# Integer weight codes in two fp32r products per chunk, scales applied in place in PSUM, pairs of batches, native fp32 scores and PV

### What does this kernel compute?

```python
def _dequant(codes, scales):          # codes 0..15, one scale per 128 rows and column
    w = codes.astype(jnp.float32) - 8.0
    return w * jnp.repeat(scales, GS, axis=0)
...
q = hidden_states @ _dequant(q_codes, q_scales)      # 32 heads of 128
k = hidden_states @ _dequant(k_codes, k_scales)      # 8 heads of 128
v = hidden_states @ _dequant(v_codes, v_scales)
...
q = _rope(q); k = _rope(k)
scores = jnp.einsum('bhqd,bhkd->bhqk', q, k) * scale + mask[None, None]   # causal
attn = jax.nn.softmax(scores, axis=-1)
out = jnp.einsum('bhqk,bhkd->bhqd', attn, v)
return out @ _dequant(o_codes, o_scales)
...
base = xf @ base_W.T ; logits = xf @ gate_W.T        # FFN: 28 experts, top 2, rank 8
h = jnp.einsum('nd,erd->ner', xf, lora_A) * gate_full[..., None] * SCALING
out = base + jnp.einsum('ner,eor->no', h, lora_B)
...
x = x + 0.5 * ffn(layernorm(x)); x = x + attn(layernorm(x)); x = x + 0.5 * ffn(layernorm(x))
```

### Which lines change?

Weights stay integer codes less 8, which one fp32r operand holds, so that each chunk of 128 rows takes two products (code by high, code by low) of 512 columns, two batches at once. The chunks have different scales: after chunk c the sum in PSUM is multiplied in place by scale c over scale c + 1, on ScalarE after chunks 0 and 1 and on VectorE after chunk 2, and the eviction multiplies by the last scale. A unit is one chunk of one task (one of ten blocks K, V, four Q, four O of one pair of batches); four tasks are under way in four PSUM banks, and 20 units stand in each of 64 slots among the scores, transposes and PV products of one item. K and Q come out transposed, so K's transposes go, and V is transposed instead. All scores and PV are native fp32. The output is accumulated transposed and turned back before the second FFN, with the activations, the first FFN's result and the FFN weights kept in DRAM meanwhile. GpSimd normalises the probabilities and converts the codes; dequantisation and the high and low parts of weights, Q, K, V and the probabilities go.

```diff
+def task_table():
+    made = {}
+    for j in range(-1, NPAIR - 1):
+        for k in range(K_, O_):
+            made[10 * j + k] = (k, j + 1)
+        if j >= 1:
+            for k in range(O_, KINDS):
+                made[10 * j + k] = (k, j - 1)
+    last = 10 * (NPAIR - 1)
+    for k in range(4):
+        made[last + 4 + k] = (O_ + k, NPAIR - 2)
+        made[last + 8 + k] = (O_ + k, NPAIR - 1)
+    table, seen = {}, [0, 0, 0, 0]
+    for t in sorted(made):
+        table[t] = (*made[t], t % 4, seen[t % 4])
+        seen[t % 4] += 1
+    return table
+TASKS = task_table()
+TAIL = 10 * (NPAIR - 1) + 8
+def unit_at(pos):
+    c = -pos % 4
+    t = (pos - 3 * c) // 4
+    return (t, c) if t in TASKS and t < TAIL else None
+PIECE_SLOTS = [0, 0, 1, 2, 3, 4, 4, 5, 6, 7]
...
+        def scales_on_dve(t, c):
+            return (t >= TAIL and t % 2 == 1) or (t < TAIL and c == 2)
...
         @block.tensor
+            def unit(t, c):
+                kind, pair, bank, nth = TASKS[t]
+                if c > 0:
+                    pe.wait_ge(scaled[bank], 3 * nth + c)
+                elif nth > 0:
+                    pe.wait_ge(freed[bank], nth)
+                group = pair // PER_G
+                if kind < O_:
+                    if c == 0:
+                        pe.wait_ge(xs_in[pair & 1], 32 * (pair // 2 + 1))
+                    at = (pair & 1) * 2 * DC * TOK + c * TOK
+                    hi, lo = xs[:, at:at + TOK], xs[:, at + DC * TOK:at + (DC + 1) * TOK]
+                else:
+                    if c == 0:
+                        pe.wait_ge(ol_done, 4 * (pair + 1))
+                    hi, lo = (oT[:, pair & 1, part, c * TOK:(c + 1) * TOK] for part in range(2))
+                if c == 0:
+                    pe.wait_ge(conv_done, group * KINDS + kind + 1)
+                at = (group & 1) * GW + kind * PW + c * P
+                code = w[:, at:at + P]
+                pe.matmul(tb[bank], code, hi, start=c == 0, stop=False, skip_group_check=True)
+                pe.matmul(tb[bank], code, lo, start=False, stop=c == 3, skip_group_check=True).then_inc(tb_done[bank], 1)
+            def u(n, k):
+                at = unit_at(20 * n + k)
+                if at is not None:
+                    unit(*at)
...
+            def scores0(n):
+                j, at = n >> 1, (n & 1) * S
+                pe.wait_ge(rope_done, 5 * (j + 1))
+                need(pe, ptc_done[0], n)
+                k = (j & 1) * TOK + at
                 for h in range(REP):
...
+            def scores1(n, half):
+                j, at = n >> 1, (n & 1) * S
+                need(pe, ptc_done[1 + half], n)
+                k = (j & 1) * TOK + at
+                for h in range(2 * half, 2 * half + 2):
+                    mm = pe.matmul(s_ps[:, 512 + h * S:512 + (h + 1) * S], heads(j)[:, h, at + P:at + S], kT[:, k:k + S],
+                                   start=True, stop=True, skip_group_check=True)
+                mm.then_inc(s_done[1 + half], 1)
...
+            def values0(n):
+                j = n >> 1
+                _, _, bank, nth = TASKS[10 * (j - 1) + V_]
+                pe.wait_ge(freed[bank], nth + 1)
+                pe.wait_ge(ptc_done[0], n + 1)
+                need(pe, ol_done, 2 * n)
+                at = (j & 1) * TOK + (n & 1) * S
+                pe.matmul(pv_ps, v[:, at:at + P], pT[:, 0:512], start=True, stop=True, skip_group_check=True).then_inc(pv_done, 1)
+            def values1(n, kc):
+                j = n >> 1
+                pe.wait_ge(ptc_done[1 + kc], n + 1)
+                if kc == 0:
+                    pe.wait_ge(ol_done, 2 * n + 1)
+                at = (j & 1) * TOK + (n & 1) * S + kc * P
+                mm = pe.matmul(pv_ps, v[:, at:at + P], pT[:, 512 * (1 + kc):512 * (2 + kc)], start=kc == 0, stop=kc == 1,
+                               skip_group_check=True)
+                if kc == 1:
+                    mm.then_inc(pv_done, 1)
+            def slot(n):
+                scores0(n)
+                u(n, 0)
+                scores1(n, 0)
+                u(n, 1)
+                scores1(n, 1)
+                u(n, 2)
+                if n > 0:
+                    values0(n - 1)
+                u(n, 3)
+                u(n, 4)
+                if n > 0:
+                    values1(n - 1, 0)
+                u(n, 5)
+                if n > 0:
+                    values1(n - 1, 1)
+                for k in range(6, 10):
+                    u(n, k)
+                p_transpose0(n)
+                for k in range(10, 14):
+                    u(n, k)
+                p_transpose1(n)
+                for k in range(14, 18):
+                    u(n, k)
+                if n % 2 == 0 and n < NITEM - 2:
+                    v_transposes(n // 2 + 1)
+                u(n, 18)
+                u(n, 19)
...
         @block.scalar
+            def scale(t, c):
+                kind, pair, bank, nth = TASKS[t]
+                if c == 3 or scales_on_dve(t, c):
+                    return
+                act.wait_ge(tb_done[bank], 4 * nth + c + 1)
+                act.activation(tb[bank], tb[bank], ACT.Copy, scale=scalar_of(kind, pair, c)).then_inc(scaled[bank], 1)
...
+            def v_evict(pair):
+                _, _, bank, nth = TASKS[10 * (pair - 1) + V_]
+                act.wait_ge(tb_done[bank], 4 * nth + 4)
+                act.activation(vT[:, :], tb[bank], ACT.Copy, scale=scalar_of(V_, pair, 3)).then_inc(vt_done, 1)
+            def v_copy(pair):
+                _, _, bank, _ = TASKS[10 * (pair - 1) + V_]
+                act.wait_ge(vtp_done, pair + 1)
+                at = (pair & 1) * TOK
+                act.activation(v[:, at:at + TOK], tb[bank], ACT.Copy).then_inc(freed[bank], 1)
...
+            def exp(n, t, hs):
+                w_ = P * (t + 1)
+                act.wait_ge(nmax_done[t], n + 1)
+                for h in hs:
+                    at = 512 * t + h * w_
+                    mm = act.activation(probs[:, at:at + w_], s_ps[:, at:at + w_], ACT.Exp,
+                                        bias=nmax[:, t, h:h + 1], accum_out=rsum[:, t, h:h + 1])
+                return mm
...
+            def o_hi(n, t):
+                act.wait_ge(pv_done, 2 * n + t + 1)
+                act.activation(o_at(n, t, 0), by_head(pv_ps), ACT.Copy).then_inc(oh_done, 1)
+            def slot(n):
+                pair = n // 2 + 1
+                has_v = n % 2 == 0 and pair < NPAIR
+                sc(n, 0)
+                exp(n, 0, range(4)).then_inc(exp_done[0], 1)
+                if n > 0:
+                    o_hi(n - 1, 0)
+                sc(n, 2)
+                sc(n, 3)
+                sc(n, 4)
+                exp(n, 1, range(2)).then_inc(exp_done[1], 1)
+                if n > 0:
+                    o_hi(n - 1, 1)
+                sc(n, 6)
+                exp(n, 1, range(2, 4)).then_inc(exp_done[1], 1)
+                sc(n, 7)
+                sc(n, 8)
+                p_copy(n, 0)
+                sc(n, 10)
+                sc(n, 11)
+                sc(n, 12)
+                if has_v:
+                    v_evict(pair)
+                sc(n, 14)
+                p_copy(n, 1)
+                p_copy(n, 2)
+                sc(n, 15)
+                sc(n, 16)
+                if has_v:
+                    v_copy(pair)
+                sc(n, 18)
+                sc(n, 19)
...
         @block.vector
+            def residual(p, src):
+                dve.wait_ge(at_done, p + 1)
+                dve.wait_ge(x1_in[p & 1], 16 * (p // 2 + 1))
+                dve.tensor_tensor(x[:, p * XB:(p + 1) * XB], src, x1_stage[p & 1], ALU.add).then_inc(x2_done, 1)
...
+            def scale(t, c):
+                kind, pair, bank, nth = TASKS[t]
+                if c == 3 or not scales_on_dve(t, c):
+                    return
+                dve.wait_ge(tb_done[bank], 4 * nth + c + 1)
+                dve.tensor_scalar(tb[bank], tb[bank], scalar_of(kind, pair, c), None, ALU.mult).then_inc(scaled[bank], 1)
+            def evict(t):
+                kind, pair, bank, nth = TASKS[t]
+                if kind == V_:
+                    return
+                s3 = scalar_of(kind, pair, 3)
+                dve.wait_ge(tb_done[bank], 4 * nth + 4)
+                if kind >= O_:
+                    acc = acc_of(kind - O_, pair)
+                    if kind == O_ and pair < PER_G:
+                        dve.wait_ge(zero_done, 2 * (pair + 1))
+                    dve.scalar_tensor_tensor(out=acc, in0=two(tb[bank]), scalar=s3, in1=acc,
+                                             op0=ALU.mult, op1=ALU.add).then_inc(freed[bank], 1)
+                    return
+                r = rope_number(kind, pair)
+                half, other = slice(0, HD // 2), slice(HD // 2, HD)
+                dve.scalar_tensor_tensor(out=two(rope_to(kind, pair)), in0=two(tb[bank]), scalar=s3,
```

(311 more changed lines are left out.)

872 lines of the change are left out of this document (317 added, 555 removed).

### Where does the old version spend its time?

One profiled execution on the slowest core, in us unless ns is written; L12 is line 12 of the kernel. 1 busy time (PEld: TensorE's weight loads), 2 busy tenths in 40 slices (PEclk: granted clock), 3 DMA queues, 4 the chain that ended last, 5 costly groups with the idle time before them and its releaser, 6 DMA issues.

```text
span 1527.7 us, 30089 instructions
## 1 busy us (share of the span) xinstructions
PE 1500.7 (98%) x10112; PEld 1378.8 (90%) x10112; DVE 1316.0 (86%) x2661; ACT 699.8 (46%) x1894; POOL 487.6 (32%) x331
## 2 busy tenths in 40 slices
PE   6998999999999999999999999999999999999998
PEld 5888899999999999999999999999999999998887
DVE  6767999999999999999999999999999988889564
ACT  5664444444444444444444444444444444445441
POOL 0112333333333333333333333333333333332000
PEclk9999999999999999999999999999999999999999
DMA  6111111110011111111001111111110000000011
GB/s 238 52 47 40 35 34 34 35 34 20 32 35 34 34 34 34 34 34 34 29 22 34 34 34 34 34 34 34 34 34 20 32 18 17 17 9 1 14 45 52
DMA packets 25765, 55.81 MB, mean 37 GB/s; under 512 B 2704, under 2 KB 3472, under 8 KB 25744
## 3 DMA queue, kind: packets, MB, share of 16 engines
q1 hardware_dynamic: 25744, 55.53, 11.0%
HBM read 51.33 MB, written 4.19 MB: 36 GB/s over the span
## 4 chain that ended last, share of the span: by engine, by line
PE 96%; DVE 2%; ACT 1%; DMA 0%; issue 0%; POOL 0%; ACTq 0%
PE ps L287 28%; PE ps L288 28%; PE ps L289 28%; PE ps L460 4%; PE ps L389 4%; PE ps L453 2%; PE ps L295 1%; PE ps L446 1%; PE ps L342 0%; DVE pT_lo L730 0%; DVE bn L692 0%; DVE qT_lo L730 0%; DMA x<-x_in 0%; DVE rope_s L889 0%; DVE x L812 0%; DVE scales L737 0%
## 5 line engine op out<-in xcount | busy, mean ns | idle before, releaser
L1019 POOL TENSOR_TENSOR rope_c<-rope_c,rope_s 128x512 f32<-128x512 f32 x128 | 164.5, 1285 | 478.3 <-DVE rope_s L889 478.3
L287 PE MATMUL ps<-xs_hi,w_hi 128*128 128x256 f32 x1024 | 290.3, 284 | 0.0
L288 PE MATMUL ps<-xs_hi,w_lo 128*128 128x256 f32 x1024 | 290.3, 284 | 0.0
L289 PE MATMUL ps<-xs_lo,w_hi 128*128 128x256 f32 x1024 | 290.3, 283 | 0.0
L646 ACT ACTIVATE probs<-ps,nmax 128x128 f32<-128x128 f32 (+1 forms) x512 | 208.5, 424 | 73.4 <-DVE nmax L916 73.2
L287 PE MATMUL ps<-w_hi,oT_hi 128*128 (+2 forms) x576 | 233.8, 406 | 0.9 <-DVE oT_lo L730 0.9
L288 PE MATMUL ps<-w_hi,oT_lo 128*128 (+2 forms) x576 | 226.0, 392 | 0.0
L289 PE MATMUL ps<-w_lo,oT_hi 128*128 (+2 forms) x576 | 225.6, 392 | 0.0
L529 ACT ACTIVATE xs_hi<-xT 128x1024 fp32r (+1 forms) x64 | 68.1, 1064 | 302.1 <-PE ps L289 302.1
L287 PEld LDWEIGHTS ps<-xs_hi,w_hi 128*128 128x128 f32 x1024 | 197.3, 193 | 0.0
L288 PEld LDWEIGHTS ps<-xs_hi,w_lo 128*128 128x128 f32 x1024 | 197.2, 193 | 0.0
(11 more groups left out here) (101 smaller groups left out, 3375.9 us busy)
## 6 DMA issues: line engine op xcount, KB each, us to landing
codes<-w_codes SPq DMA_DIRECT2D x64, 320.0 KB
scales<-w_scales SPq DMA_DIRECT2D x64, 320.0 KB
out<-x SPq DMA_DIRECT2D x8, 512.0 KB, 2.8
x<-x_in SPq DMA_DIRECT2D x1, 2560.0 KB, 13.6
xT<-f_weights SPq DMA_DIRECT2D x7, 320.0 KB, 6.3
codes<-f_weights SPq DMA_DIRECT2D x7, 320.0 KB
x<-x_in SPq DMA_DIRECT2D x3, 512.0 KB, 4.9
cosq<-cos_q SPq DMA_DIRECT2D x1, 128.0 KB, 13.0
```

The lines of the kernel that those rows point to most:

```text
L287: pe.matmul(ps, a_hi, b_hi, start=first, stop=False, skip_group_check=True)
L288: pe.matmul(ps, a_lo, b_hi, start=False, stop=False, skip_group_check=True)
L289: return pe.matmul(ps, a_hi, b_lo, start=False, stop=last, skip_group_check=True)
L1019: pool.tensor_tensor(q, q, rope_s[:, 2 * b:2 * b + 2, :], ALU.add).then_inc(rope_done[b], 1)
```

### How long did it take before?

| | before |
|---|---|
| time, median of 3 | 1528.92 us |
| span of the profiled execution | 1527.7 us |
| TensorE (PE) busy | 1500.7 us, 98% |
| VectorE (DVE) busy | 1316.0 us, 86% |
| ScalarE (ACT) busy | 699.8 us, 46% |
| GpSimd (POOL) busy | 487.6 us, 32% |
| granted TensorE clock | 0.98 to 1.00 in every stretch |
| share of TensorE in the chain that ended last | 96% |

### What was predicted before the run?

The prediction took the loop between VectorE's order and TensorE as the bound: 64 slots of 19.5 us on average, 1250 us, plus 247 + 20 us, sum 1517 us. It forecast 1510 us, 1420 to 1580 us in 8 of 10 cases.

### Faster or slower?

New time over old: 1.1075, so slower.

The kernel after takes 1693.52 us (median of four runs, 1693.32 to 1694.54), the kernel before 1529.06 us in the same rounds: a ratio of 1.1075, 95% interval 1.1059 to 1.1091. It is 10.8% slower, where faster was forecast.

What follows compares the result with a forecast made beforehand.

Steps and rivals of the forecast that it cites:

- The saving on TensorE: Projection products per item: 14.2 us become 9.2 us; native fp32 scores and PV go from 4.4 to 5.3 us.
- the terms listed for VectorE: VectorE per slot: maxima with masks 3.3 us, five rescales 3.5, evictions 6.9, output low parts 1.4; some 15.5 us.
- The loop: Second PV waits for the first's low part behind VectorE work: odd slots 20.7 us, even 18.4, 1250 us for 64.
- full clock in a loop full of waits: Attention slots: durations taken from the kernel before, where TensorE was busy all 300 us at full clock.
- the sum of 1517 us: Whole kernel: 1250 us for 64 slots plus 247 + 20 us outside; taken as 1510 us for a little more hiding.
- The ends: Outside the attention slots: FFNs, extra turning back, residuals and start-up take 247 + 20 us.
- The strongest way to slower: Attention slots: handover and rescales waiting behind exponentials add 1 us a slot, about 1575 us; slower overall had chance 0.35.
- TensorE's own bound: Attention slots: 16.1 us of TensorE work each, 247 + 64 x 16.1 = 1275 us if it bound; not expected to hold.

### Why was the prediction wrong?

**The main cause.** The kernel is slower because of where one VectorE operation stands in VectorE's order. The second PV product reuses the PSUM bank of the first, and must wait until VectorE has taken the low part of the first one's output; VectorE does that behind both row maxima, a rescale and an eviction. TensorE waits 3.8 us in odd slots and 1.9 us in even ones, and from 300 to 1500 us it then works at half clock in all 27 odd slots and in every second even one. With that operation moved ahead of the rescale and the eviction, and nothing else changed, the kernel took 1476.1 us instead of 1693.5, 3.5% less than the kernel before (ratio 0.9647, 0.9631 to 0.9664).

**The saving on TensorE: right in kind.** The prediction counted 14.2 us of projection products per item becoming 9.2 us, with native fp32 scores and PV at 0.22 us per 128 columns costing 0.9 us more. At full clock the trace after steps its code products at 0.23 us and its first scores at 0.89 us for eight, as counted. TensorE had less to do: in the kernel with VectorE's order alone, at full clock, it was busy some 17.1 us a slot, against 20.0 us before and 16.1 us in the forecast (an estimate from 277.0 of 300 us and slots of 17.6 and 19.5 us; busy counts the overlapping ends of pipelined products). The forecast that this would not be the bound was right too. Slips of adding up change nothing: 9.2, 5.3 and 1.5 us make 16.0 us and not 16.1, 247 us with 64 slots of 16.1 us make 1277 us and not 1275, and the terms listed for VectorE make 15.1 us a slot and not 15.5 (it was busy some 15.2 us, 204.8 of 300 us at 22.2 us a slot).

**The loop: right in kind, mis-sized by 0.8 us a slot.** The prediction named this loop, the second PV behind the first one's low part, and priced the slots at 20.7 us (odd) and 18.4 us (even). With the clock kept up by products that fill the wait, they measured 22.0 and 19.0 us, and 20.35 us on average instead of 19.55, which is about 50 us over 63 slots. Where these 0.8 us lie was not isolated. The chain of waits of after shows two candidates: rescales and evictions with a scale operand took 0.75 us, where operations without one take 0.69 us, and GpSimd adds a rope part ahead of the last normalisation, of which the prediction says nothing:

```profile
716.79 1.28 POOL q L1108
718.07 1.01 POOL probs L1119
719.07 0.04 issue
719.12 1.09 PE ps L476 x8
```

**The step that failed: full clock in a loop full of waits.** Every term of the slot was taken from rows of before, where the granted clock was 1.00 and TensorE did not wait once from 300 to 1200 us. The same forecast gave an odd slot 20.7 us for 16.1 us of TensorE work, so TensorE had to idle for 4.6 us of it, and it did not ask what the clock does then. In the odd slot shown it fell to 0.50 for 6.1 us behind a wait of 3.8 us, and all 27 odd slots from 300 to 1500 us show the same slow PV pair; the mean in 600 to 900 us was 0.90. Filling the wait with idle products at unchanged handovers gave 97 us back (1693.5 to 1596.1). Of the 176 us between the sum of 1517 us and the measured time this is the largest part; about 50 us are the loop and 20 us the ends, and some 9 us are not placed. The clock alone does not explain the miss: without its 97 us the direction would still have been missed, since 1596.1 us is 4.3% above before.

**The ends: 20 us short.** The two FFNs, start-up and turning back were put at 267 us. Outside the 63 slots there are 309 us, of which one slot of 22 us belongs to the stage; the 287 us that are left are 20 us over the sum. The stretch ahead of the first scores has grown by 23 us and ran at a clock of 0.77 from 120 to 158.5 us; the one behind the last scores has grown by 24 us. No run isolated these.

**The strongest way to slower** was put at 1 us a slot for handovers, 1575 us. The slots at full clock were 0.8 us longer than the sum, so this was about the right size; the clock, which it did not have, cost another 1.5 us (97 us over 63 slots).

**What the change is worth.** With VectorE's order alone changed, 1476 us is some 200 us above the 1275 us that were put down as TensorE's own bound: at 18.5 us a slot and full clock VectorE is busy 82% of 600 to 900 us, TensorE 92%. What holds that kernel was not tried; GpSimd's share of the last chain is 12% there, 4% in after. Moving TensorE's units ahead of the second PV instead gave 1531.2 us, and both moves together 1562.2 us. The waits suggest why, though no run isolated it: units put into the wait delay the second PV, and with it what stands behind its output on the other engines.

### What carries over to other kernels?

When work leaves the full engine and the others join its inner loop, write the loop down operation by operation in each engine's order, and put first the operation that frees a shared PSUM bank: one such move was worth 13% here. Price TensorE's work behind a wait of some microseconds at half clock as well as at full clock, for here the half clock cost 97 us on top of the wait itself. Here a mean granted clock of 0.90 in a steady stage, with no engine full, was the sign to look for; filling the wait with idle products tells the two costs apart.

### What did the runs show of the hardware?

- In after, even slots with the same wait of 1.9 us kept the full clock (second PV 1.10 and 1.02 us) and lost it for a while (1.66 and 1.78 us) in turn, and one wait of 3.81 us, at 224.7 us, was followed by full speed. In the kernel without the chunk-2 rescale, waits of 2.94 us were followed by the half clock in 12 of 27 odd slots and by full speed in the others, and in its 27 even slots waits of 1.3 us by full speed. The length of one wait did not settle the clock. Why the even slots alternate stays open.
- In-place operations on PSUM of 128 x 512 with a scale per partition took 0.755 us on VectorE and 0.664 us on ScalarE, against 0.69 us for VectorE's mask addition and 0.60 us for ScalarE's plain copies.
- At full clock a record of native fp32 work took 0.11 us per 128 columns; a product has two records, a transpose one. A native fp32 PV of 512 columns took 0.86 us of the chain at full clock and 1.71 us at half clock, a code product of 512 columns 0.23 and 0.43 us.
